# Splitting the embedding tables from the raw pieces, the low halves on VectorE

## The edit

ScalarE writes the high half with the scale applied, straight from the raw piece, into a home that is not part of that piece: four homes lie in what were two of the scaled buffers (pieces 6, 7, 0, 1 and then 8, 9), and the other high halves go into the second half of the storage of the piece two before. VectorE then writes raw x scale - high over the first half of the raw piece. GpSimd has no part in the tables any more, and neither VectorE nor ScalarE makes a scaled copy. The low halves have places in VectorE's list: 0 to 7 are new there, 8 to 15 stand where `emb_scaled` stood.

```diff
+        def piece(s, m):
+            if s == 1:
+                return parts[:, m, 0]
+            if m in HOME_OF:
+                return homes[:, HOME_OF.index(m) % 4]
+            return parts[:, m - 2, 1]
...
+        HOME_OF = (6, 7, 0, 1, None, None, NDOWN, NDOWN + 1)
+        homes = scaled_sb[:, PIECE:].bitcast(F16).rearrange("p (n c) -> p n c", n=4)
...
             def emb_hi(m):
-                if m < VECTOR_SCALED:
-                    act.wait_ge(sem("dn_scales"), 1 if m < 2 else 2)
-                    if m >= NSCALED:
-                        act.wait_ge(sem("emb_lo"), m - NSCALED + 1)
-                    copy(scaled[:, m % NSCALED], raw_emb[:, m * PIECE:(m + 1) * PIECE], col(ws + (DN0 if m < 2 else DN))).then_inc(sem("dn_scaled"), 1)
-                    act.wait_ge(sem("dn_scaled"), m + 1)
-                else:
-                    act.wait_ge(sem("scaled"), m - VECTOR_SCALED + 1)
-                copy(parts[:, m, 0], scaled[:, m % NSCALED]).then_inc(sem("emb_hi"), 1)
+                act.wait_ge(sem("dn_scales"), 1 if m < 2 else 2)
+                if m >= NDOWN:
+                    act.wait_ge(sem("upw_scales"), 1)
+                if m >= 2 and m not in HOME_OF:
+                    act.wait_ge(sem("emb_lo"), m - 1)
+                if m in (NDOWN, NDOWN + 1):
+                    act.wait_ge(sem("z_full"), 2 * BLOCKS)
+                copy(piece(0, m), raw_emb[:, m * PIECE:(m + 1) * PIECE], emb_scale(m)).then_inc(sem("emb_hi"), 1)
...
-            def emb_scaled(m):
-                dve.wait_ge(sem("emb_lo"), m - NSCALED + 1)
-                dve.tensor_scalar(scaled[:, m % NSCALED], raw_emb[:, m * PIECE:(m + 1) * PIECE], col(ws + UP), None,
-                                  ALU.mult).then_inc(sem("scaled"), 1)
+            def emb_lo(m):
+                dve.wait_ge(sem("emb_hi"), m + 1)
+                dve.scalar_tensor_tensor(piece(1, m), raw_emb[:, m * PIECE:(m + 1) * PIECE], emb_scale(m), piece(0, m),
+                                         ALU.mult, ALU.subtract).then_inc(sem("emb_lo"), 1)
...
             top8_pairs(2)
+            emb_lo(0)
...
             ranks()
+            emb_lo(1)
             select()
...
             softmax()
+            emb_lo(2)
             indices()
+            emb_lo(3)
...
+            emb_lo(4)
             build(0)
+            emb_lo(5)
             add_mlp(0)
             add_mlp(1)
+            emb_lo(6)
             build(1)
+            emb_lo(7)
...
-            emb_scaled(NDOWN)
+            dve.sem_inc(sem("upw_scales"), 1)
+            emb_lo(NDOWN)
             product(0)
-            emb_scaled(NDOWN + 1)
+            emb_lo(NDOWN + 1)
             product(1)
-            emb_scaled(NDOWN + 2)
+            emb_lo(NDOWN + 2)
             g_lo(0)
             product(2)
...  (and so on: every emb_scaled is an emb_lo in the same place)
...
-            def emb_lo(m):                                    # on GpSimd
-                pool.wait_ge(sem("emb_hi"), m + 1)
-                pool.tensor_tensor(parts[:, m, 1], scaled[:, m % NSCALED], parts[:, m, 0], ALU.subtract).then_inc(sem("emb_lo"), 1)
```

More of the change, by code:

```diff
@@ L79, in dense_kernel @@
         parts = embs[:, :].bitcast(F16).rearrange("p (m s c) -> p m s c", m=NPIECE, s=2)
+        def piece(s, m):
[4 more added lines that the diff above has]
+            return parts[:, m - 2, 1]
         def down_w(s, k, i):
             at = k * BLOCKS * P + (i % BLOCKS) * P
-            return parts[:, i // BLOCKS, s, at:at + P]
+            return piece(s, i // BLOCKS)[:, at:at + P]
         def up_w(s, i):
             at = (i % BLOCKS) * D
-            return parts[:, NDOWN + i // BLOCKS, s, at:at + D]
+            return piece(s, NDOWN + i // BLOCKS)[:, at:at + D]
         a = Region(embs, NDOWN * PIECE)
@@ L150, in dense_kernel @@
         NSCALED = 3
-        VECTOR_SCALED = 8
+        HOME_OF = (6, 7, 0, 1, None, None, NDOWN, NDOWN + 1)
         scaled_sb = sbuf("scaled", NSCALED * PIECE)
+        homes = scaled_sb[:, PIECE:].bitcast(F16).rearrange("p (n c) -> p n c", n=4)
         scaled = scaled_sb[:, :].rearrange("p (n c) -> p n c", c=PIECE)
-        squared = [scaled[:, n].bitcast(BF16) for n in (0, 1, 0, 2, 2, 2)]
+        squared = [scaled[:, n].bitcast(BF16) for n in (0, 0, 0, 0, 0, 0)]
         squared += [late[:, P_LATE + n * PIECE:P_LATE + (n + 1) * PIECE].bitcast(BF16) for n in (0, 1, 0)]
@@ L219, in dense_kernel, with emb_scale @@
         UNUSED = 80
+        def emb_scale(m):
+            return col(ws + (DN0 if m < 2 else DN if m < NDOWN else UP))
         def weight_parts(m):
@@ L593, in squares @@
             def squares(n, src, into):
-                if n >= 2:
+                if n >= 1:
                     act.wait_ge(sem("squares"), n)
@@ L1165, in _ @@
             link(dve.scalar_tensor_tensor(col(EXP_OUT), col(EXP_OUT), 1.0 / W_SCALE, col(pw + UP), ALU.mult, ALU.mult))
-            emb_scaled(NDOWN)
+            dve.sem_inc(sem("upw_scales"), 1)
+            emb_lo(NDOWN)
             product(0)
-            emb_scaled(NDOWN + 1)
+            emb_lo(NDOWN + 1)
             product(1)
-            emb_scaled(NDOWN + 2)
+            emb_lo(NDOWN + 2)
             g_lo(0)
             product(2)
-            emb_scaled(NDOWN + 3)
+            emb_lo(NDOWN + 3)
             product(3)
             g_lo(1)
-            emb_scaled(NDOWN + 4)
+            emb_lo(NDOWN + 4)
             build(3)
@@ L1180, in _ @@
             product(4)
-            emb_scaled(NDOWN + 5)
+            emb_lo(NDOWN + 5)
             product(5)
-            emb_scaled(NDOWN + 6)
+            emb_lo(NDOWN + 6)
             build(4)
-            emb_scaled(NDOWN + 7)
+            emb_lo(NDOWN + 7)
             g_lo(4)
@@ L1245, in _ @@
                 h_lo(c)
-                if c == 2:
-                    emb_lo(0)
-            emb_lo(1)
             select()
[L1250 to L1259, removed]
             for k in range(EARLY, len(ITEMS)):
```

## The computation

```python
x = L0_attn_out                                   # (8, 512, 256) float32
x = x + attention(layernorm(x))                   # linear attention with decay
h = layernorm(x)
q = (h @ Wq.T) -> 2 groups x 4 heads x 64
sim = einsum(q, keys)                             # 128 keys for each group and head
sx, ix = top_k(sim[0], 8);  sy, iy = top_k(sim[1], 8)
scores, pk = top_k(all 64 sums of a head, 8)      # 32 experts for each token
indices = ix * 128 + iy                           # out of range ones are clamped to 4095
w = silu(h . down_embed[indices]) * softmax(scores)
x = x + (silu(h @ Wg.T) * (h @ Wu.T)) @ Wd.T + sum(w * up_embed[indices])
```

## Baseline

| | before |
|---|---|
| time, median of 3 (lowest to highest) | 228.01 us (227.56 to 229.31) |
| profiled execution: its time, its span | 229.6 us, 227.8 us |
| VectorE busy | 183.8 us, 81% |
| TensorE matmul busy | 183.9 us, 81% |
| ScalarE busy | 131.5 us, 58% |
| GpSimd busy | 77.2 us, 34% |
| share of VectorE in the chain that ended last | 49% |

### Its profile

How to read it: one execution, slowest core, us unless ns; L and a number is a source line. 1 busy time by engine, 2 the same in 40 slices (tenths; PEclk the granted TensorE clock), 3 DMA queues, 4 the chain that set the end, 5 groups by cost and what they waited for, 6 DMA issues and landing times.

```text
span 227.8 us, 3313 instructions; the slowest of 8 cores (222.0 to 227.8 us)
## 1 busy us (share of the span) xinstructions
PE 183.9 (81%) x1202; PEld 120.8 (53%) x1202; DVE 183.8 (81%) x399; ACT 131.5 (58%) x175; POOL 77.2 (34%) x41
## 2 busy tenths in 40 slices
PE   7399957969997899499986699349698694979992
PEld 2368942433432366177532365134487483969882
DVE  1637777199999999899999999999999999999000
ACT  2594477279378999776992986082643434255000
POOL 0230000009735675822352746053408230304300
PEclk9769996799999999979999799958799799799999
DMA  4999993019900010000000000000000000000000
GB/s 132 222 304 338 319 334 95 0 62 298 374 9 0 20 50 25 0 1 0 3 0 0 0 0 3 0 1 0 3 0 0 4 0 23 3 0 26 23 0 26
DMA packets 5648, 15.36 MB, mean 67 GB/s; under 512 B 1088, under 2 KB 3904, under 8 KB 4224
## 3 DMA queue, kind: packets, MB, share of 16 engines
q1 hardware_dynamic: 5360, 14.89, 21.1%
q10 hardware_dynamic: 272, 0.26, 0.3%
HBM read 14.10 MB, written 0.52 MB: 64 GB/s over the span
## 4 chain that ended last, share of the span: by engine, by line
DVE 49%; PE 9%; issue 7%; ACT 2%; POOL 2%; DVEq 0%; ACTq 0%
PE psum L524 8%; DVE small L1054 7%; DVE late L1086 6%; DVE one_hot L1057 5%; DVE small L1046 5%; DVE one_hot L1059 4%; DVE scaled L1100 4%; DVE embs L282 4%; DVE scaled L1086 2%; DVE small L960 2%; POOL one_hot L1242 2%; DVE one_hot L989 1%; DVE small L803 1%; DVE small L970 1%; DVE zone L978 1%
## 5 line engine op out<-in xcount | busy, mean ns | idle before, releaser
L524 PE MATMUL psum<-embs 128*128 128x256 f16 x384 | 47.1, 287 | 5.4 <-POOL embs L282 2.9
L1233 POOL TENSOR_TENSOR embs<-scaled,embs 128x1024 f16<-128x1024 f32 x16 | 36.1, 2259 | 41.1 <-ACT embs L560 41.0
L332 PE MATMUL psum<-small,embs 128*128 128x512 f16 x192 | 46.6, 394 | 2.3 <-ACT zone L677 2.3
L524 PEld LDWEIGHTS psum<-embs 128*128 128x128 f16 x384 | 39.2, 103 | 12.1 <-issue 3.0
L560 ACT ACTIVATE embs<-scaled 128x1024 f16<-128x1024 f32 x22 | 23.3, 1057 | 22.5 <-DVE scaled L1100 16.1
L332 PEld LDWEIGHTS psum<-small,embs 128*128 128x128 f16 x192 | 18.9, 102 | 24.5 <-ACT zone L677 4.2
L510 PE MATMUL psum<-one_hot 128*128 128x128 f16 x256 | 18.8, 233 | 15.5 <-ACT small L560 6.9
L510 PEld LDWEIGHTS psum<-one_hot 128*128 128x128 f16 x256 | 17.4, 118 | 18.9 <-issue 17.7
L332 PE MATMUL psum<-small,late 128*128 128x512 f16 x96 | 21.6, 379 | 2.6 <-DVE zone L978 2.0
L677 ACT ACTIVATE zone<-psum,small 128x512 f32<-128x512 f32 x32 | 20.9, 680 | 4.5 <-PE psum L332 4.5
L418 PE MATMUL psum<-one_hot,small 128*128 128x512 f16 x48 | 14.2, 453 | 5.0 <-DVE small L771 3.0
(11 more groups left out here) (149 smaller groups left out, 308.8 us busy)
## 6 DMA issues: line engine op xcount, KB each, us to landing
embs<-in_down SPq DMA_DIRECT2D x4, 1024.0 KB, 21.4
embs<-in_up SPq DMA_DIRECT2D x4, 1024.0 KB, 11.1
zone<-in_wg SPq DMA_DIRECT2D x1, 1024.0 KB, 10.8
zone<-in_wu SPq DMA_DIRECT2D x1, 1024.0 KB, 12.8
zone<-in_wd SPq DMA_DIRECT2D x1, 1024.0 KB, 14.5
zone<-in_wq SPq DMA_DIRECT2D x1, 512.0 KB, 10.5
late<-small SPq DMA_DIRECT2D x16, 32.0 KB, 1.9
out<-late SPq DMA_DIRECT2D x4, 128.0 KB, 1.7
```

Of the source, the lines that this page charges most:

```text
L332: last = pe.matmul(dst, stat(s, k), mov(m, k), start=(n == 0), stop=(n == 3 * ks - 1))
L524: last = pe.matmul(bank(UP_BANK[c % 2])[:, 0:D], g_s[:, c % 2, m, i, :], up_w(w, i), start=(i == 0 and (m, w) == HALVES[0]), stop=(i == NI ...
L1233: pool.tensor_tensor(parts[:, m, 1], scaled[:, m % NSCALED], parts[:, m, 0], ALU.subtract).then_inc(sem("emb_lo"), 1)
```

## Timing with the edit

Run time went up by 3.1%.

The changed kernel took 235.05 us (median of 4, 234.75 to 235.67) against 228.32 us of the kernel before in the same runs: 3.1% slower, ratio 1.0312, 95% interval 1.0261 to 1.0363. The profiled execution took 234.75 us, its span was 233.0 us.

A forecast was written before the change was run, and what follows sets the result against it. The prediction took VectorE to bound the kernel where the change acts. Work alone gave -9 us and waits +15, sum +6 us, some absorbed later: 233.5 us, 80% range 227.5 to 239.

The forecast's parts named there:

- VectorE sets the time here, so what its list gains or loses moves the end: From about 65 to 203 us waits chain nearly unbroken along VectorE; changes to its list before 165 us move the end.
- Eight new splits at 1.2 us, 9.6 us: Eight low halves of down pieces, added to VectorE's list, were to take 1.2 us each, adding 9.6 us.
- Scaling passes exchanged for splits, 1 us less: On VectorE, eight splits at 1.2 us replace eight scaling passes of 10.6 us in sum, 1 us less.
- Contention given back, 18 us: Without GpSimd's low halves, some ten VectorE stretches of about 1.9 us between 92 and 160 us go, 18 us.
- Waits for high halves, 17 us: VectorE's splits wait for ScalarE: about 5 us at pieces 5 and 6, 11 at 8 to 14, 1 at 0.
- Two of those hidden in old waits, and some of the rest absorbed later: About 2 us of VectorE's new waits fall in waits already there; some of the +6 us sum is absorbed later.

## Review

### Why the prediction was right

The forecast was 233.5 us, 73% for slower; 235.05 us was measured, against 228.32 before. The main cause is that each split on VectorE now waits for ScalarE, and that this put the two engines into a strict turn at the up pieces. A split needs the high half of its own piece, ScalarE makes that high half only after it has rounded VectorE's last product, and the split is the next thing on VectorE's list. VectorE stood idle for 15.9 us in front of splits, 11.2 of them in this turn, at pieces 9 to 12. Before, the scaling pass stood in that place and needed nothing new from ScalarE. With ScalarE's high halves of the up pieces moved one place earlier, and not one operation changed, the kernel took 225.02 us, 10 us less than the change and 1.5% below the kernel before (ratio 0.9848, 0.9781 to 0.9915). TensorE's granted clock isn't behind that: between a core at 0.940 in the changed kernel and one at 0.945 in this one, the waits for high halves fell by 8.7 us and the span by 8.6 us.

- **VectorE sets the time here, so what its list gains or loses moves the end.** Held as the sum goes: VectorE was busy 19.34 of the 20 us from 125 to 145 us before and 9.33 of them after, and its stretch from the third build to the seventh product grew by 4.7 us, most of what the whole span grew (5.2). But the chain no longer runs along VectorE alone. Between 92.4 and 112.0 us it lies on TensorE, whose blocks of `z` come before the silu that ScalarE does ahead of the high half of piece 6.
- **Eight new splits at 1.2 us, 9.6 us.** A little short. Each took 1.28 us, and the one for down piece 1 took 3.38 us, because GpSimd's product in the selection of experts ran beside it; together 12.3 us. Shrinking all eight to 64 columns gave back only about 4 us (ratio to before 1.0108 instead of 1.0312), since VectorE then waited 4.28 us instead of 1.13 for the high half of piece 5. That was on another chip, where the granted clock was near 0.83 and TensorE's blocks of `z` set this stretch; at a higher clock the share isn't measured.
- **Scaling passes exchanged for splits, 1 us less.** About even: 10.6 us against 10.3.
- **Contention given back, 18 us.** Held, a little larger: VectorE's other work fell by 20.8 us. Net, VectorE's work fell by 8.8 us, where the forecast had 9. A GpSimd subtraction put back behind each high half cost 17.5 us (252.55 us), which shows the contention to be real and on the chain; it stood in a worse place than before, so it is no measure of the 20.8.
- **Waits for high halves, 17 us.** Right in sum (15.9), less so in parts: 2.7 us at pieces 5 and 6 instead of 5, since VectorE reached piece 5 at 108.2 us and not at 106, two of these us being the long split of piece 1; 13.2 us at pieces 8 to 14 instead of 11; none at piece 0 instead of 1.
- **Two of those hidden in old waits, and some of the rest absorbed later.** This missed. VectorE had only 1.0 us of waits in that stretch before, so 14.9 us of waits were added, where the forecast had 15: one less in sum and one less hidden, and that the two cancel is luck. With the 8.8 us of work saved this makes 6.1 us, and none of it shows as absorbed: 6.7 us between the medians, where the forecast had 5.5. Of the 1.5 us between forecast and result, 0.5 is the share that was to be absorbed and 0.3 is that the kernel before took 228.32 us and not 228.01; the rest isn't placed.

The Trainium skill, "SBUF — State Buffer", section "Who interferes with whom", says that a VectorE instruction with two SBUF inputs contends with a GpSimd instruction that reads SBUF, and one with a single SBUF input outside the two-port modes doesn't. The runs agree: beside GpSimd the split (two SBUF inputs) went from 1.28 to 3.02 us, and the product that started at 126.90 us in the kernel before, beside a GpSimd subtraction from 126.59, took 0.74 us as ever, one of its inputs being in PSUM. The scaling pass, with one table input in SBUF, did stretch beside GpSimd, from 0.75 to 2.65 us; no run here shows in which mode it ran.

With the high halves of down pieces 5 to 7 moved earlier as well, the waits fell again, from 9.4 to 4.8 us, but the kernel's time showed no further gain (226.29 us, from 225.08 to 231.25). Cores with a granted clock of 0.91 or more did gain 2.8 us on average (218.7 against 221.5 us). The time is that of the slowest core, and on the two slowest, at a clock of 0.83, VectorE then waited 2.1 us for TensorE. Left open is what the move is worth where no core has the lower clock.

### What to carry to other kernels

When an operation takes over the place of another in a fixed list, compare what each waits for, not only what each costs. If the old one needed nothing new and the new one needs another engine's latest output, the two engines can end up taking turns, even where the costs are the same. Walk both lists over one round; if each engine's idle bracket ends at the other's operation, move the producer one place ahead, which was worth 10 us here at no cost in work. And work taken off GpSimd can give back time on VectorE, but what takes its place has to be counted too: here 20.8 us were given back, and 12.0 us of new work and 14.9 us of new waits came for them.

### What the runs showed of the hardware

A split on VectorE that meets a GpSimd operation isn't slowed in proportion to its own length: it ends shortly after GpSimd's. The split of 64 columns, 0.28 us alone, took 2.38 us beside GpSimd's selection product (kernel with the down splits shrunk; VectorE, then GpSimd):

```profile
88.05 2.38 DVE L1112 SCALAR_TENSOR_TENSOR embs<-embs,small,scaled 128x64 f16<-128x64 f32 x1
```

```profile
88.01 2.35 POOL L1259 TENSOR_TENSOR one_hot<-one_hot,small 128x1024 f32<-128x1024 f32 x1 [5.92 <-DVE small L1003]
```

It ended at 90.43 us and GpSimd's at 90.36 us. The full split beside the subtraction put back ended at 137.66 us and GpSimd's at 136.57 us. The 0.07 and 1.09 us in between are each 0.2 us less than the split takes alone. The Trainium skill has a rule for this in "SBUF — State Buffer", section "SBUF: two separate sides": the shared pair of ports is an exclusive lock for the whole instruction, and who starts first has it. These two splits agree with that. The start times in the records don't tell who has the ports: at 134.64 us VectorE's split has the earlier record, by 0.04 us, and was the one held. The kernel before shows the other side: beside a VectorE product that took its usual 1.2 us, GpSimd's product in the selection took 3.47 us, and 2.34 us after the change.

TensorE's granted clock over 125 to 145 us was 0.91 before and 0.83 after. After an idle stretch of 7.46 us in the changed kernel its sixteen scatter matmuls took 1.87 us, and 1.06 us a turn later. The chain that ended last doesn't touch TensorE between 112.0 and 208.9 us of that execution, so this cost nothing there that it shows; no run took it apart.
